# Gate and value projections of a pair-weighted average: from column tiles over stacked high and low parts to two row tiles of 64 partitions, one row each

**Trace summary.** How to read it: one execution, slowest core, us unless ns; L and a number is a source line. 1 busy time by engine, 2 the same in 40 slices (tenths; PEclk the granted TensorE clock), 3 DMA queues, 4 the chain that set the end, 5 groups by cost and what they waited for, 6 DMA issues and landing times.

```text
span 3019.8 us, 157947 instructions
## 1 busy us (share of the span) xinstructions
PE 2879.1 (95%) x70202; PEld 2077.4 (69%) x70202; DVE 2230.7 (74%) x3341; ACT 1948.7 (65%) x3192; POOL 1734.7 (57%) x624
## 2 busy tenths in 40 slices
PE   7787669999999999999999999999999999999999
PEld 4555447777777777777777777777777777777776
DVE  7999976777777677777677777776777777777775
ACT  5666556666666666666666666666666666666665
POOL 4877665556555555656555565555556555555650
PEclk9998879999999999999999999999999999999999
DMA  8988612211222221122222112222211222221111
GB/s 360 389 349 335 268 44 66 66 55 45 65 66 66 66 66 56 46 65 66 66 66 66 55 49 62 66 66 66 66 58 48 61 66 66 66 66 56 51 57 38
DMA packets 213569, 286.78 MB, mean 95 GB/s; under 512 B 5366, under 2 KB 202104, under 8 KB 202248
## 3 DMA queue, kind: packets, MB, share of 16 engines
q1 hardware_dynamic: 211776, 276.84, 27.0%
q0 software_dynamic: 192, 0.59, 0.1%
q10 hardware_dynamic: 1032, 0.21, 0.0%
HBM read 227.29 MB, written 50.33 MB: 92 GB/s over the span
## 4 chain that ended last, share of the span: by engine, by line
PE 86%; DVE 7%; issue 4%; POOL 1%; DMA 1%; ACT 0%; ACTq 0%; DVEq 0%; POOLq 0%; SPq 0%
PE pair L1040 51%; PE pair L1071 11%; PE pair L1056 11%; PE pair L1095 4%; DVE reg_o L812 4%; PE pair L1097 3%; PE pair L1096 3%; PE pair L1083 3%; DVE reg_a L829 1%; DVE reg_g L777 1%; DMA reg_z<-in_L_conv_z 0%; POOL ln_rstd L488 0%; PE pair L977 0%; POOL reg_g L306 0%; POOL reg_x L490 0%
## 5 line engine op out<-in xcount | busy, mean ns | idle before, releaser
L1040 PE MATMUL pair<-wth,reg_v 128*32 128x384 f16 x24576 | 1686.9, 327 | 4.2 <-issue 3.8
L628 ACT ACTIVATE reg_g<-pair,wback 128x384 f32<-128x384 f32 x1024 | 594.4, 580 | 832.3 <-PE pair L1056 832.1
L1040 PE MATMUL pair<-reg_w,reg_v 128*32 128x384 f16 x12288 | 1048.9, 326 | 1.8 <-issue 1.8
L901 DVE TENSOR_TENSOR reg_v<-pair,reg_v 128x512 f16<-128x512 f32 x768 | 530.6, 691 | 538.8 <-ACT reg_v L636 535.5
L1040 PEld LDWEIGHTS pair<-wth,reg_v 128*32 128x32 f16 x24576 | 673.1, 97 | 316.7 <-issue 9.4
L936 DVE TENSOR_TENSOR reg_g<-pair,reg_g 128x768 f16<-128x768 f32 x512 | 488.6, 954 | 126.8 <-ACT reg_g L660 121.7
L483 POOL TENSOR_TENSOR reg_x<-reg_x,ln_mean 128x1536 f32<-128x1536 f32 x64 | 176.9, 2764 | 669.5 <-DVE ln_mean L856 669.5
L912 DVE SCALAR_TENSOR_TENSOR pair<-pair,reg_g 128x768 f32<-128x768 f32 x512 | 494.9, 967 | 82.0 <-PE pair L1040 72.4
L636 ACT ACTIVATE reg_v<-pair 128x512 f16<-128x512 f32 x768 | 454.0, 591 | 1.6 <-PE pair L1071 1.6
L660 ACT ACTIVATE reg_g<-pair 128x768 f16<-128x768 f32 x512 | 415.7, 812 | 55.3 <-DVE pair L912 53.1
L1040 PEld LDWEIGHTS pair<-reg_w,reg_v 128*32 128x32 f16 x12288 | 339.6, 97 | 117.4 <-issue 4.0
(11 more groups left out here) (136 smaller groups left out, 4111.4 us busy)
## 6 DMA issues: line engine op xcount, KB each, us to landing
reg_v<-in_x SPq DMA_DIRECT2D x12, 4096.0 KB, 12.7
reg_x<-in_x SPq DMA_DIRECT2D x64, 768.0 KB, 5.3
reg_o<-in_x SPq DMA_DIRECT2D x64, 768.0 KB, 4.8
out<-reg_o SPq DMA_DIRECT2D x64, 768.0 KB, 7.3
reg_x<-in_L_conv_z SPq DMA_DIRECT2D x36, 1024.0 KB, 11.6
reg_z<-in_L_conv_z SPq DMA_DIRECT2D x36, 1024.0 KB, 12.0
mk<-in_L_conv_mask POOLq DMA_DIRECT2D x3, 192.0 KB, 2.9
reg_w<-in_L_conv_w_v ACTq DMA_DIRECT2D x1, 64.0 KB
```

The lines of the kernel that those rows point to most:

```text
L628: act.activation(gate[:, s % 2, a, :], ps_g[:, 0:N], ACT.Sigmoid, scale=wback[:, 1:2]).then_inc(g_sb, 1)
L901: dve.tensor_tensor(vl[at].rearrange("p u n -> p (u n)"), ps_vx[i % 2][:, :], vh[at].rearrange("p u n -> p (u n)"), op=ALU.subtract).then_ ...
L1040: last = mm(ps_o[c % 2][32 * j:32 * j + 32, a, :], v[:, b, T * s + k, h * HC:(h + 1) * HC], w[:, k, h, :], start=k == 0 and n == 0, stop=k ...
```

**Timings so far.**

| What | us |
|---|---|
| median of 3 runs | 3023.32 |
| profiled execution: its time | 3021.64 |
| profiled execution: its span | 3019.8 |
| TensorE matmul busy | 2879.1 (95%) |
| VectorE busy | 2230.7 (74%) |
| ScalarE busy | 1948.7 (65%) |
| GpSimd busy | 1734.7 (57%) |
| ScalarE, 128 x 384 sigmoid (x1024) | 0.580 each |
| ScalarE, 128 x 512 copy of v (x768) | 0.591 each |
| ScalarE, 128 x 768 copy of the gated row (x512) | 0.812 each |
| VectorE, 128 x 512 low part of v (x768) | 0.691 each |
| VectorE, 128 x 768 gating (x512) | 0.967 each |
| VectorE, 128 x 768 low part of the gated row (x512) | 0.954 each |

**Reference program.**

```python
zn = layer_norm(z, gamma_z, beta_z)                      # z: 1 x 384 x 384 x 128
logits = einsum('bqkz,zh->bhqk', zn, w_z) + b_z          # 8 heads
w = softmax(logits + INF * (mask - 1), axis=-1)
mn = layer_norm(group_norm(x), gamma_m, beta_m)
v = (mn @ w_v + b_v).reshape(B, S, N, 8, 32)
g = sigmoid(mn @ w_g + b_g).reshape(B, S, N, 8, 32)
o = einsum('bhqk,bskhc->bsqhc', w, v)
out = x + (o * g).reshape(B, S, N, 256) @ w_o + b_o
```

**Change tried.**

`xt` of a pair is laid out anew: row 2k in partitions 0 to 63 and row 2k + 1 in 64 to 127, with the high and the low part beside each other along the free axis. `turn_x` makes that with 24 transposes of 32 columns instead of six of 128. `project` and `gate_of` use two row tiles of 64 partitions, one for each row of the pair, all 128 output columns, and three terms (high x high, high x low, low x high) instead of two over 128 partitions; the two rows go to two banks of PSUM. `ps_g` and `ps_v` have two banks each, so that the turned x shares a bank with the gate and the output shares the banks of v. ScalarE's sigmoid takes 128 x 768 (two rows) at a time, and v is taken in a part of 128 x 1024 and one of 128 x 512. The steps go by pairs. x is loaded once into four raw buffers and the residual is formed from them, without a second load.

```diff
-PERIOD = 2 * R
-FIRST = 16
-LEAD_X = 6
-V_ODD = 3
-V_EVEN = 2
+PAIRS = R // 2
+PERIOD = 2 * PAIRS
+FIRST = PERIOD
+LEAD = 2
 AFTER = 2
+RAW = 4
...
-        xa = reg_x[:, 0:3072].rearrange("p (b r c) -> p b r c", b=2, c=C)
+        xr = [reg[:, i * 1536:(i + 1) * 1536].rearrange("p (r c) -> p r c", c=C)
+              for reg, i in ((reg_x, 0), (reg_x, 1), (reg_z, 2), (reg_z, 3))]
+        xw = reg_z[:, 0:3072].rearrange("p (b r c) -> p b r c", b=2, c=C)
-        xt = reg_a[:, 0:3072].bitcast(F16).rearrange("p (s n) -> p s n", s=2 * R)
+        xt = reg_a[:, 0:3072].bitcast(F16).rearrange("p (q l n) -> p q l n", q=PERIOD, l=2)
...
-        ps_vx, ps_g, ps_p = bank[4:6], bank[6], bank[7]
-        ps_xt = bank[5].bitcast(F16)
-        ps_lg, ps_back, ps_w = bank[4], bank[5], bank[6:8]
+        ps_g = pair[2][:, :].rearrange("p (s n) -> p s n", s=2)
+        ps_v = pair[3][:, :].rearrange("p (s n) -> p s n", s=2)
+        ps_xt = bank[4].bitcast(F16)
+        ps_lg, ps_back = bank[4], bank[5]
+        ps_gn = bank[7]
...
+        def v_rows(v, k, part):
+            rows = v[:, k // PAIRS % 2, T * 2 * (k % PAIRS):T * 2 * (k % PAIRS) + 2 * T, :]
+            rows = rows.rearrange("p (s t) n -> p s t n", s=2)
+            return rows[:, :, 0:T - 1, :].rearrange("p s t n -> p s (t n)") if part == 0 else rows[:, :, T - 1, :]
...
-            def load_res(row, slot):
-                sp.dma_start(ob[:, slot, :, :, :].rearrange("p s t c -> p s (t c)"),
-                             x_rows[:, bass.ds(row, R), :]).then_inc(res_load[slot], 16)
...
+                if not isinstance(it, int) or m + 2 < NG:
+                    n = m - 2
+                    wait(sp, res_ready, it, RAW, n + 1)
+                    if not isinstance(it, int) or n >= 0:
+                        load_x(count(it, RAW * R, (m + 2) * R), (m + 2) % RAW)
...
+            def shift(it, m):
+                wait(pool, xr_load[m % RAW], it, 16, 16 * (m // RAW + 1))
+                if isinstance(it, int) and RAW * it + m == 1:
+                    pool.wait_ge(zt_pe, 4 * (NB - 1))
+                    pool.wait_ge(zst_done, NB - 1)
+                wait(pool, xlo_done, it, RAW, m - 1)
+                pool.tensor_tensor(xw[:, m % 2, :, :], xr[m % RAW], mean_b, op=ALU.subtract).then_inc(ln_shifted, 1)
...
+            def residual(it, m):
+                r = ob[:, m % 2, :, :, :].rearrange("p s t c -> p (s t) c")
+                wait(pool, out_store[m % 2], it, 16 * RAW // 2, 16 * (m // 2))
+                pool.tensor_tensor(r, xr[m % RAW], bo_b, op=ALU.add).then_inc(res_ready, 1)
...
+                def sigmoid(g, a):
+                    wait(act, g_pe, it, 2 * PERIOD, 2 * g + a + 1)
+                    if a == 0:
+                        wait(act, gated_sb, it, 2 * PERIOD, 2 * g - 2)
+                    act.activation(gate[:, g % 2, :, a, :], ps_g[:, :, 0:N], ACT.Sigmoid, scale=wback[:, 1:2])\
+                       .then_inc(g_sb, 1)
+                def v_hi(k, part):
+                    wait(act, v_pe, it, 2 * PERIOD, 2 * k + part + 1)
+                    if part == 0:
+                        wait(act, o_pe, it, 2 * PERIOD, 2 * k - 2 * R + 2)
+                    else:
+                        wait(act, p_pe, it, PERIOD, k - 2)
+                    act.activation(v_rows(vh, k, part), ps_v[:, :, 0:D * (2 - part)], ACT.Copy).then_inc(vh_sb, 1)
+                def gated_hi(c):
+                    wait(act, gated_sb, it, 2 * PERIOD, c + 1)
+                    wait(act, p_pe, it, PERIOD, (c - 4) // 2 + 1)
+                    act.activation(gt[:, c % 4, 0, :, :], ps_o[c % 2], ACT.Copy).then_inc(ghi_sb, 1)
+                if exists(it, q, -1):
+                    gated_hi(2 * q - 1)
+                if exists(it, q, 1):
+                    v_hi(q + 1, 1)
...
+                if exists(it, q, LEAD):
+                    k = q + LEAD
+                    wait(act, x_pe, it, PERIOD, k + 1)
+                    act.activation(xt[:, k % PERIOD, :, :].rearrange("p l n -> p (l n)"), ps_xt[:, 0:2 * N], ACT.Copy)\
+                       .then_inc(xt_sb, 1)
+                    v_hi(k, 0)
+                if exists(it, q, 0):
+                    gated_hi(2 * q)
+                if exists(it, q, 1):
+                    sigmoid(q + 1, 0)
...
+                if exists(it, q, 1):
+                    sigmoid(q + 1, 1)
...
+                def v_lo(k, part):
+                    wait(dve, vh_sb, it, 2 * PERIOD, 2 * k + part + 1)
+                    dve.tensor_tensor(v_rows(vl, k, part), ps_v[:, :, 0:D * (2 - part)], v_rows(vh, k, part),
+                                      op=ALU.subtract).then_inc(vl_sb, 1)
+                def gated(c):
+                    wait(dve, o_pe, it, 2 * PERIOD, c + 1)
+                    wait(dve, g_sb, it, 2 * PERIOD, 2 * (c // 2) + 2)
+                    dve.scalar_tensor_tensor(ps_o[c % 2], ps_o[c % 2], 1.0 / W_SCALE, gate[:, c // 2 % 2, c % 2, :, :],
                                              ALU.mult, ALU.mult).then_inc(gated_sb, 1)
+                def gated_lo(c):
+                    wait(dve, ghi_sb, it, 2 * PERIOD, c + 1)
+                    dve.tensor_tensor(gt[:, c % 4, 1, :, :], ps_o[c % 2], gt[:, c % 4, 0, :, :],
+                                      op=ALU.subtract).then_inc(glo_sb, 1)
+                if exists(it, q, -1):
+                    gated_lo(2 * q - 1)
+                if exists(it, q, 1):
+                    v_lo(q + 1, 1)
+                if exists(it, q, -2):
+                    k = q - 2
+                    n = k // PAIRS
+                    wait(dve, p_pe, it, PERIOD, k + 1)
+                    wait(dve, res_ready, it, 2, n + 1)
+                    o = ob[:, n % 2, 2 * (k % PAIRS):2 * (k % PAIRS) + 2, :, :].rearrange("p s t c -> p s (t c)")
+                    dve.scalar_tensor_tensor(o, ps_v[:, :, D:D + T * C], oscale[:, 0:1], o,
+                                             ALU.mult, ALU.add).then_inc(fin_sb, 1)
+                if exists(it, q, 0):
+                    gated(2 * q)
+                if exists(it, q, LEAD):
+                    v_lo(q + LEAD, 0)
+                if exists(it, q, 0):
+                    gated_lo(2 * q)
+                    gated(2 * q + 1)
...
+            HALVES = (slice(0, C), slice(C, 2 * C))
+            TERMS = ((0, wvg_hi), (0, wvg_lo), (1, wvg_hi))
...
+                def turn_x(k):
+                    m = k // PAIRS
+                    if k % PAIRS == 0:
+                        pe.wait_ge(xlo_done, m + 1)
+                    if k > 1:
+                        pe.wait_ge(g_sb, 2 * k - 2)
+                    elif k:
+                        pe.wait_ge(xt_sb, k)
+                    for l in range(2):
+                        for t in range(T):
+                            u = l * T + t
+                            for j in range(4):
+                                last = nc.tensor.transpose(
+                                    ps_xt[32 * j:32 * j + 32, u * P:(u + 1) * P],
+                                    xs[:, m % 2, 2 * (k % PAIRS) + j // 2, t, l * C + j % 2 * 32:l * C + j % 2 * 32 + 32],
+                                    ident_h[:, :])
+                    last.then_inc(x_pe, 1)
+                def project(k, part):
+                    if part == 0:
+                        pe.wait_ge(xt_sb, k + 1)
+                        if k > 3:
+                            pe.wait_ge(fin_sb, k - 3)
+                    if 2 * k + part > 0:
+                        pe.wait_ge(vl_sb, 2 * k + part)
+                    for t in range(T - 1) if part == 0 else (T - 1,):
+                        for n, (l, w) in enumerate(TERMS):
+                            for r, rows in enumerate(HALVES):
+                                last = mm(ps_v[:, r, t % 2 * D:(t % 2 + 1) * D],
+                                          xt[rows, k % PERIOD, l, t * P:(t + 1) * P], w[rows, 0:D],
+                                          start=n == 0, stop=n == 2)
+                    last.then_inc(v_pe, 1)
+                def gate_of(g, a):
+                    if g + a:
+                        pe.wait_ge(g_sb, 2 * g + a)
+                    for n, (l, w) in enumerate(TERMS):
+                        for r, rows in enumerate(HALVES):
+                            last = mm(ps_g[:, r, 0:N], w[rows, D + a * P:D + (a + 1) * P], xt[rows, g % PERIOD, l, :],
+                                      start=n == 0, stop=n == 2)
...
+                def output(n):
+                    pe.wait_ge(glo_sb, 2 * n + 2)
+                    if n:
+                        pe.wait_ge(fin_sb, n)
+                    for r in range(2):
+                        for t in range(T):
+                            o = ps_v[:, r, D + t * C:D + (t + 1) * C]
+                            for a in range(2):
+                                g_hi, g_lo = (gt[:, (2 * n + r) % 4, l, a, t * P:(t + 1) * P] for l in range(2))
```

(233 more changed lines are left out.)

97 lines of the change are left out of this document (21 added, 76 removed).

**Outcome.** Run time went down by 3.4%.

The kernel after took 2920.99 us (median of 4 runs, 2916.57 to 2921.49) against 3022.1 us before (4 runs); ratio 0.9663, 95% interval 0.9651 to 0.9675. The two profiled spans are 3019.8 and 2914.7 us, 105.1 us apart. The medians are 101.1 us apart: the profiled execution after was the fastest of its four (2916.57 us).

The account below looks back on a forecast made before the run. The prediction took TensorE to bound the second stage. From 10.06 us a pair, 0.65 less streaming and about 0.25 more for shape changes, with transposes re-estimated, made about 9.75, 75 us in all: 2950 us, range 2905 to 3020.

Parts of the forecast that it names:

- six gate terms and nine v terms: Gate and v on TensorE: 0.98 and 0.97 us, 1.95 us a pair instead of 2.60, 0.65 us less.
- Two rows side by side: Gate and v on TensorE: the two row tiles stream side by side as column tiles do, 1.95 us a pair.
- strongest counter-case: Gate and v: row tiles run one after the other, 3.9 us, pair about 11.7, kernel about 3440; slower had 0.16.
- Weight loads of 128 columns: Each row tile: loads that can't keep up would be a milder form of the slower case; no size given.
- a change of tile shape: TensorE's order of work: 0.10 us each, two or three a pair before, five after, about 0.25 us more.
- forecast of about 9.75 us: Pair of rows in the second stage: 0.3 us less than 10.06 us, or 75 us in all.
- the transposes at 0.3 to 0.6 us: The 24 small transposes of a pair, four abreast in the average's shape: 0.3 to 0.6 us against 0.43.
- New waits: Shared PSUM banks: a few new waits each pair, closest with about half a microsecond; may take part of the gain.
- The step that failed: Kernel outside the 256 pairs of about 2575 us: the rest, some 448 us, is not touched.

**Why the prediction was right on the pair and short on the rest.**

**Main cause.** TensorE bounded the second stage before and after (99.83 and 100.00 of 100 us busy), and the change has it stream less: six gate terms and nine v terms a pair of rows instead of eight and twelve column-tiled groups, at the same 0.163 and 0.108 us each. That is 0.65 us a pair, of which 0.3 was given back (below); the usual pair went from 10.06 to 9.74 us. With a fourth term added to the kernel after, so that it streams as many columns as the kernel before, the pair went from 9.74 to 10.39 us and the kernel to 3087.01 us, above the 3022.1 us of before. None of the gain is left without the shorter stream. It is not the smaller number of matmuls either: with 12 of the 30 for gate and v left out of each pair, the pair took 9.73 us against 9.74.

**Two rows side by side.** The prediction took it that two row tiles of 64 partitions stream together as four column tiles do; its strongest counter-case had them run in turn, at about 3440 us. They stream together: a gate term of both rows begins 0.16 us before the next one, as a group of four column tiles did. With the second row's matmuls left out of the gate and of two thirds of v, the kernel took 2915.9 us (one run; the kernel after took 2916.57 to 2921.49) and its pair 9.73 us, where a cost of their own would have taken 0.81 us off each pair. Weight loads of 128 columns into each tile kept up too, as the terms follow each other no more slowly than the groups before.

**What was given back.** The prediction priced a change of tile shape on TensorE (128 x 32, 64 x 128 or 128 x 128) at 0.10 us from one gap in the kernel before, counted five of them a pair after against two or three before, and put 0.25 us on it. The trace after has five gaps of 0.09 to 0.11 us. Before there were two (into the output and out of the transposes), so 0.28 us came back. The transposes took 0.34 us, against 0.32 before without the gap that followed them. That makes 10.06 - 0.65 + 0.28 + 0.02 = 9.71 us; the pair measured 9.74. The first term behind a change of shape takes up to 0.02 us longer than the others (0.12 against 0.108 us, 0.18 against 0.163), which fits the rest.

That the forecast of about 9.75 us was met to 0.01 is partly luck. The prediction's own terms, with the transposes at 0.3 to 0.6 us in place of 0.43, add up to between 9.53 and 9.83 us, with 9.68 in the middle, and it gave no reason for taking 9.75. It also had the gap behind the old transposes twice, in the 0.43 us and among the changes of shape.

The Trainium skill, "TensorEngine Tiling (Array Packing)", Key Properties, says that a change of tiling mode drains TensorE; the gaps agree, at about 0.1 us each.

**New waits.** The prediction expected that PSUM banks shared between x and the gate, and between v and the output, might take a part of the gain. They took next to none: between 435 and 2890 us TensorE's waits for another engine are 3.7 us once, for GpSimd near the start, and 0.5 us once.

**The step that failed** is that the rest of the kernel outside the 256 usual pairs, some 448 us, is not touched: the prediction summed undisturbed pairs only, 75 us. The usual pairs gave 256 x 0.325 = 83 us of the 105 between the two profiles, and 22 us more came from the rest:

- About 6 us in the ramp, the time before the second stage is under way. The first average starts at 409.14 us instead of 415.30, since GpSimd no longer works on the second group of rows while VectorE masks the last logits. With that GpSimd order put back alone the first average started at 416.12 us and the kernel took 2927.4 us.
- About 15 us in fewer irregular pairs, those that take longer than the usual one (22 us beyond it before, 7 us after). Before, TensorE stood now and then with nothing in the profile to wait for, mostly just after transfers had filled the DMA engines. The transfer rate before, in 40 slices of the 13 us from 1447 us, with the second load of x (for the residual) in them, was

```profile
GB/s 354 371 369 371 373 376 369 381 144 24 9 7 0 0 0 0 5 113 125 121 279 371 371 376 376 315 7 0 2 9 0 0 0 0 0 0 0 50 0 0
```

and TensorE's timeline had two gaps in that time:

```profile
1451.64 0.34 PE L1040 MATMUL pair<-wth,reg_v 128*32 128x384 f16 x3 [0.55 <-issue]
...
1457.88 0.34 PE L1040 MATMUL pair<-wth,reg_v 128*32 128x384 f16 x3 [1.28 <-issue]
```

Both gaps begin 1 to 2 us after a stretch at full rate has ended. Instructions arrive by DMA as well, in packets of 16 KB on a queue of their own (q8, 547 packets before and 482 after), presumably most of them for TensorE, which has 140404 of the 157947 instructions. In this stretch a packet started at 1440.89 us and the next only at 1449.30, when the first full stretch ended, then one at 1455.26, when the second did; the mean distance is 4.85 us. The same holds all over the second stage. Successive matmuls start more than 0.32 us apart in 30 places, and in 29 of them TensorE goes on 1.3 to 1.6 us after such a packet has landed, with that packet or the one before it started 7.1 to 8.4 us after its predecessor. So TensorE was short of instructions in these places. That the data held the packets up is inferred from when they are late, and the next run bears it out in part.

With the second load of x cut to an eighth in the kernel before, the kernel took 3014.47 us, a ratio of 0.9985 (0.9975 to 0.9995), and the irregular time fell from 22 to 13 us in the profiled run, 15 gaps instead of 30. Seven times one gap had followed another within 7 us; with the small load none did. So the double load is a part of it. What takes the rest away isn't settled. The kernel after has nearly as many late packets (28 over 7 us apart, against 34) but only three gaps behind them. With fewer matmuls (62010 instead of 70202) a packet lasts it 5.30 us instead of 4.85, so the same delay seldom leaves TensorE without work; that reading is not shown by a run of its own, and the change also spaces the transfers in another way.

**What to carry to other kernels.**

Where TensorE is the bound, count the slots that are streamed, not the matmuls: two half-height tiles share a slot, so splitting 128 partitions of stacked high and low parts into one half for each row turns four products in two full slots into the three that are needed in one and a half. Take off about 0.1 us for every change of tile shape that this puts into the order of the work, and keep small transposes in the shape of their neighbours. Then look at the ramp and the irregular periods too; a rearrangement moves them, here by 22 of 105 us.

**What the runs showed of the hardware.**

- Row tiles run ahead of each other. With the three terms of one row all written before those of the other, they still began in twos, at 1505.60, 1505.77 and 1505.93 us, and the time was 2919.93 us against 2920.99. The Trainium skill, "TensorE: Matmul & The Clock Gate", The mechanism, says that matmuls start and end in program order. The trace differs for matmuls of different row tiles in one group, and the measurement decides.
- A VectorE instruction of 0.56 us took 3.66 and 3.76 us while GpSimd worked on 128 x 1536 elements, and ended 0.4 us after it. The Trainium skill, "SBUF — State Buffer", SBUF: two separate sides, says that a VectorE instruction with two SBUF inputs and a GpSimd instruction that reads SBUF hold a shared pair of ports in turn, each for its whole length. The masks read two SBUF operands, and the trace agrees.
